# Norm phases of a four-stage network: statistics moved from 512 columns to 4

## The chip, the cores and the metric
The kernel runs on one core of one Trainium2 chip. The metric is the time of one execution in microseconds (us), the median over several. A core has five engines: TensorE (PE in the profile; its weight loads are PEld) for matrix products, VectorE (DVE), ScalarE (ACT), GpSimd (POOL) and SyncE (SP), which here issues the transfers (DMAs). Each runs its own instructions in order; they meet through semaphores. TensorE writes to PSUM, eight banks of 128 partitions x 512 f32 values.

## What is computed
Four sequences of 1024 tokens, 128 features each. Four stages follow each other, each inside `x = layernorm(x + stage(x))`: a latent attention; six layers of windowed attention with a gated feed-forward; a convolution with a gated recurrence and a feed-forward; two more layers of windowed attention with feed-forward. The norms, cut from the reference:

```python
def _layernorm(x, axis=-1, eps=1e-05):
    m = jnp.mean(x, axis=axis, keepdims=True)
    v = jnp.var(x, axis=axis, keepdims=True)
    return (x - m) / jnp.sqrt(v + eps)
...
h = shift_token(x)          # second half of the features comes from the token before
mu = h.mean(-1, keepdims=True)
var = h.var(-1, keepdims=True)
h = (h - mu) / jnp.sqrt(var + 1e-05) * lg + lb
...
def _rmsnorm(x, gamma):
    n = jnp.sqrt(jnp.sum(x * x, axis=-1, keepdims=True))
    return x / jnp.maximum(n, 1e-12) * math.sqrt(x.shape[-1]) * (gamma + 1.0)
```

## The kernel before
Activations stay on the chip with features along the 128 partitions and the 4096 tokens along the free dimension, in the buffers `xa`, `xb`, `xres` and `hn`. The program is a sequence of phases. Each phase is one block in which every engine has its own list of instructions, and `phase_end` closes it with a barrier of all engines. So no work of one phase lies beside work of the next.

`Norm.phase` is one such phase, called 15 times in a run. Eight calls are inner norms, between the attention and the feed-forward of a layer (six layers of the stage L0, two of L1, inside a device loop): kind "layer", two terms of `xb`, the second shifted by a token, with gain and bias, written to `hn`. Four are outer norms, kind "layer", of the sum of `xres` and a second buffer, written to `xa` and again to `xres` (`out2`). Three are RMS norms, kind "rms", in the stage "gru". Two of the outer norms also carry `sp_work`: SyncE loads the weights, the rotation tables and the masks of the next family and waits for them.

The tokens are taken in `CH` = 8 chunks of `HALF` = 512, and the chunks in pairs. For a chunk of a layer norm TensorE multiplies by a centring matrix (L165, one 512-column product per term, stationary the matrix, moving the activations) into PSUM `cen`. ScalarE squares it (L196). TensorE multiplies the squares by `mean`, a matrix with 1/128 everywhere (L173), so each partition of `var` holds the same variances, 512 of them. From them ScalarE makes a first guess of the inverse root, by Ln (L204) and Exp (L210), and VectorE improves it by one Newton step in three operations (L234, L242, L247) and scales the centred chunk (L253). ScalarE applies gain and bias and writes the chunk (L185), or copies it (L188), in a function `finish` that is called for the pair before, behind the squares. For `out2` GpSimd copies each written chunk (L261). An RMS norm has no centring; VectorE holds the mean of squares above a floor (L225) before the Ln.

The order on each engine is written out by hand, pair by pair. Every semaphore starts at `LEAD` = 4, so that waits for chunks before the first pass; the engines add this at the start of the block, VectorE at L218. Buffers in the arena are doubled (`n % 2`), PSUM banks are four deep (`n % 4`). ScalarE's function table is loaded first (L177).

The attention phases are of interest for their shapes: L985 and L1024 are TensorE transposes of 128x128 f32 tiles, L1061 is a 128x128 by 128x128 product in f32 that is accumulated over 4 tiles, L974 a 512-column product. In the profile a product in f32 stands as two records with a load each, a transpose as one.

Of the kernel before, what the change touches and what calls it, by code (L numbers as in the profile page):

```python
# [8 lines left out]
ALU = mybir.AluOpType  # L9
# [38 lines left out]
class Machine:  # L48


    def __init__(self, nc, ctx):
        self.nc, self.ctx = nc, ctx
        self.sems = []
        self.settled = self.sem("settled")
        sb = self.sb
        self.xa = sb("xa", [P, X0 + TOK + PAD])
        self.xb = sb("xb", [P, X0 + TOK])
        self.xres = sb("xres", [P, X0 + TOK])
        self.hn = sb("hn", [P, TOK + HALF])
# [4 lines left out]
        self.mean = sb("mean", [P, P])  # L64
# [33 lines left out]
class Norm:  # L98


    def __init__(self, m):
        self.m = m
        self.sq, at = m.carve(0, [P, 2, HALF])
        self.lnv, at = m.carve(at, [P, 2, HALF])
        self.y0, at = m.carve(at, [P, 2, HALF])
        self.t1, at = m.carve(at, [P, 2, HALF])
        self.t2, at = m.carve(at, [P, 2, HALF])
        self.t3, at = m.carve(at, [P, 2, HALF])
        self.un, at = m.carve(at, [P, 2, HALF])
        self.fl, at = m.carve(at, [P, 2, HALF])  # L110
        self.s_cen = m.sem("norm_centred")
        self.s_sq = m.sem("norm_squared")
        self.s_var = m.sem("norm_variance")
        self.s_floor = m.sem("norm_floored")
# [5 lines left out]
        self.s_un = m.sem("norm_scaled")  # L120
        self.s_out = m.sem("norm_written")

    def phase(self, kind, terms=None, src=None, gain=None, bias=None, out=None, out_at=0, out2=None, sp_work=None):
# [5 lines left out]
        nc, m, s = self.m.nc, self.m, self  # L129
        layer = kind == "layer"  # L130

        ln_scale = 2.0 ** 24
        floor = 1e-24 / P
        eps = NORM_EPS if layer else 0.0
        CH = TOK // HALF
        pairs = [(n, n + 1) for n in range(0, CH, 2)]

        def cen(n):
            return m.psum[:, n % 4, :]

        def var(n):
            return m.psum[:, 4 + n % 4, :]

        def chunk(buf, n, at=X0):
            return buf[:, at + n * HALF:at + (n + 1) * HALF]

        with nc.Block() as block:  # L147
            if sp_work:
                block.sync(sp_work)

            @block.tensor
            def _(pe):
                pe.sem_inc(s.s_cen, LEAD)
                pe.sem_inc(s.s_var, LEAD)
                for pair in pairs:
                    for n in pair:
                        if not layer:
                            break

                        pe.wait_ge(s.s_un, after(n - 4))  # L160
                        for i, (mat, buf, shifted) in enumerate(terms):

                            cut = 1 if shifted and n % 2 == 0 else 0
                            at = X0 + n * HALF + cut - shifted
                            mm = nc.tensor.matmul(cen(n)[:, cut:HALF], mat[:, :], buf[:, at:at + HALF - cut], start=i == 0, stop=True,  # L165
                                                  skip_group_check=True)
                        mm.then_inc(s.s_cen, 1)
                    for n in pair:

                        pe.wait_ge(s.s_sq, after(n))  # L170

                        pe.wait_ge(s.s_t1, after(n - 4))
                        nc.tensor.matmul(var(n), m.mean[:, :], s.sq[:, n % 2, :], start=True, stop=True, skip_group_check=True).then_inc(s.s_var, 1)  # L173

            @block.scalar
            def _(act):
                act.preload_act_table_set("natural_log_exp_and_others")  # L177
                for x in (s.s_sq, s.s_ln, s.s_y0, s.s_out):
                    act.sem_inc(x, LEAD)

                def finish(n):

                    act.wait_ge(s.s_un, after(n))
                    if gain is not None:
                        nc.scalar.activation(chunk(out, n, out_at), s.un[:, n % 2, :], ACT.Identity, scale=gain,  # L185
                                             bias=bias if bias is not None else 0.0).then_inc(s.s_out, 1)
                    else:
                        nc.scalar.activation(chunk(out, n, out_at), s.un[:, n % 2, :], ACT.Copy).then_inc(s.s_out, 1)  # L188

                for pair in pairs:  # L190
                    for n in pair:

                        act.wait_ge(s.s_var, after(n - 2))
                        if layer:
                            act.wait_ge(s.s_cen, after(n))
                        nc.scalar.activation(s.sq[:, n % 2, :], cen(n) if layer else chunk(src, n), ACT.Square).then_inc(s.s_sq, 1)  # L196
                    for n in pair:
                        if n >= 2:
                            finish(n - 2)
                    for n in pair:  # L200

                        act.wait_ge(s.s_var if layer else s.s_floor, after(n))
                        act.wait_ge(s.s_y0, after(n - 2))
                        nc.scalar.activation(s.lnv[:, n % 2, :], var(n) if layer else s.fl[:, n % 2, :], ACT.Ln, scale=ln_scale,  # L204
                                             bias=eps * ln_scale).then_inc(s.s_ln, 1)
                    for n in pair:
                        act.wait_ge(s.s_ln, after(n))

                        act.wait_ge(s.s_t3, after(n - 2))  # L209
                        nc.scalar.activation(s.y0[:, n % 2, :], s.lnv[:, n % 2, :], ACT.Exp, scale=-0.5,  # L210
                                             bias=12 * float(np.log(2.0))).then_inc(s.s_y0, 1)
                for n in pairs[-1]:
                    finish(n)

            @block.vector
            def _(dve):
                for x in (s.s_floor, s.s_t1, s.s_t2, s.s_t3, s.s_un):
                    dve.sem_inc(x, LEAD)  # L218

                def floored(pair):  # L220
                    for n in pair:
                        dve.wait_ge(s.s_var, after(n))

                        dve.wait_ge(s.s_ln, after(n - 2))
                        nc.vector.tensor_scalar(s.fl[:, n % 2, :], var(n), floor, None, ALU.max).then_inc(s.s_floor, 1)  # L225

                if not layer:
                    floored(pairs[0])
                for i, pair in enumerate(pairs):
                    for n in pair:  # L230

                        dve.wait_ge(s.s_y0, after(n))
                        dve.wait_ge(s.s_t2, after(n - 2))
                        nc.vector.scalar_tensor_tensor(s.t1[:, n % 2, :], var(n), eps if layer else floor, s.y0[:, n % 2, :],  # L234
                                                       ALU.add if layer else ALU.max, ALU.mult).then_inc(s.s_t1, 1)
                    if not layer and i + 1 < len(pairs):

                        floored(pairs[i + 1])
                    for n in pair:
                        dve.wait_ge(s.s_t1, after(n))  # L240
                        dve.wait_ge(s.s_t3, after(n - 2))  # L241
                        nc.vector.scalar_tensor_tensor(s.t2[:, n % 2, :], s.t1[:, n % 2, :], -0.5, s.y0[:, n % 2, :],  # L242
                                                       ALU.mult, ALU.mult).then_inc(s.s_t2, 1)
                    for n in pair:
                        dve.wait_ge(s.s_t2, after(n))
                        dve.wait_ge(s.s_un, after(n - 2))
                        nc.vector.scalar_tensor_tensor(s.t3[:, n % 2, :], s.t2[:, n % 2, :], 1.5, s.y0[:, n % 2, :],  # L247
                                                       ALU.add, ALU.mult).then_inc(s.s_t3, 1)
                    for n in pair:
                        dve.wait_ge(s.s_t3, after(n))  # L250

                        dve.wait_ge(s.s_out, after(n - 2))
                        nc.vector.tensor_tensor(s.un[:, n % 2, :], cen(n) if layer else chunk(src, n), s.t3[:, n % 2, :],  # L253
                                                ALU.mult).then_inc(s.s_un, 1)

            if out2 is not None:
                @block.gpsimd
                def _(pool):
                    for n in range(CH):
                        pool.wait_ge(s.s_out, after(n))  # L260
                        nc.gpsimd.tensor_copy(chunk(out2, n, out_at), chunk(out, n, out_at))  # L261
# [1984 lines left out]
```

## Time and profile before

| | us |
|---|---|
| median of 3 runs | 6055.45 |
| lowest, highest | 6046.13, 6065.56 |
| profiled execution, its own time | 6047.62 |
| its span in the trace | 6045.8 |
| busy: TensorE products / loads | 5180.8 / 3176.5 |
| busy: VectorE, ScalarE, GpSimd | 3982.2, 3674.3, 3081.5 |
| mean granted clock of TensorE | 0.937 |

The times below come from one profiled execution. A clock of 1.00 is 2.4 GHz, 0.50 is 1.2 GHz. In the view in order of time, a row merges neighbouring instructions of one form: "x2" with 1.29 us is two instructions, whose durations overlap by a little.

### The profile page before, as it was taken

To read this page: it belongs to the slowest core of one execution; us is meant where nothing else is said; L and a number is where in the kernel's file an instruction comes from. 1 tells how busy PE (TensorE), PEld (TensorE's weight loads), DVE (VectorE), ACT (ScalarE), POOL (GpSimd) and SP (SyncE) were. 2 spreads that over 40 slices of the span, in tenths; PEclk is the share of its full clock that TensorE was granted. 3 is DMA by queue.
4 is the path that set the end of the run, shared out by engine and by line. 5 is a ranking of instruction groups with operands and counts; after the bars stand their busy time and mean duration, and the time that the engine had idled before them with its cause. 6 is when DMAs were issued, how large, how long until landed. Compare 5 with 4: busy or idle time off the path is not lost. (4 is left out here: it accounts for less than half of the span.)

```text
span 6045.8 us, 196293 instructions
## 1 busy us (share of the span) xinstructions
PE 5180.8 (86%) x77434; PEld 3176.5 (53%) x77434; DVE 3982.2 (66%) x5953; ACT 3674.3 (61%) x8150; POOL 3081.5 (51%) x3879
## 2 busy tenths in 40 slices
PE   3888799988998899889988998899974678888887
PEld 1333266646664566456654666466631236645653
DVE  2777577746774677557755776477644558856884
ACT  2666577736774577557764776477632336644663
POOL 0000188817882688458844886388700026624660
PEclk7899899989998999999989999899996789999999
DMA  2100011101110111111110111111100000000000
GB/s 89 29 24 23 31 38 38 38 22 37 38 38 28 31 38 38 34 26 39 38 36 23 38 38 29 30 38 38 34 17 4 0 24 0 0 7 4 0 0 21
DMA packets 151849, 166.12 MB, mean 27 GB/s; under 512 B 47167, under 2 KB 116828, under 8 KB 149468
## 3 DMA queue, kind: packets, MB, share of 16 engines
q1 hardware_dynamic: 151004, 154.43, 9.5%
q8 instruction: 582, 9.54, 0.7%
q14 instruction: 263, 2.15, 0.1%
HBM read 45.07 MB, written 8.39 MB: 9 GB/s over the span
## 5 line engine op out<-in xcount | busy, mean ns | idle before, releaser
L1216 POOL TENSOR_TENSOR arena<-arena 128x1024 f32<-128x1024 f32 x384 | 906.2, 2360 | 618.3 <-DVE arena L1150 367.5
L1134 ACT ACTIVATE arena<-psum 64x256 f32<-64x256 f32 x1536 | 581.8, 379 | 401.5 <-PE psum L1052 388.2
L974 PE MATMUL psum<-arena 128*128 128x512 f32 x1536 | 747.1, 610 | 82.3 <-ACT arena L1079 58.1
L1222 POOL TENSOR_TENSOR arena<-arena,att_rinv 128x1024 f32<-128x1024 f32 x384 | 731.5, 1905 | 30.1
L1165 DVE TENSOR_REDUCE att_mx<-psum 128x8 f32<-128x512 f32 x384 | 265.5, 691 | 646.9 <-PE psum L1015 646.9
L261 POOL COPY xres<-xa 128x512 f32<-128x512 f32 x32 | 19.4, 616 | 1160.4 <-ACT xa L188 1160.4
L314 PE MATMUL psum<-hn,ffn_w 128*114 (+3 forms) x972 | 454.3, 619 | 118.5 <-ACT L332 118.5
L1146 DVE TENSOR_TENSOR arena<-psum,arena 128x1024 f32<-128x1024 f32 x384 | 465.9, 1213 | 99.6 <-ACT arena L1085 99.6
L1150 DVE TENSOR_TENSOR arena<-psum,arena 128x512 f32<-128x512 f32 x768 | 489.9, 678 | 0.0
L1052 PEld LDWEIGHTS psum<-arena 64*64 64x64 f32 x24576 | 398.6, 136 | 157.0 <-issue 156.9
L1061 PE MATMUL psum<-arena 128*128 128x128 f32 x3072 | 458.5, 294 | 19.9 <-ACT arena L1134 19.9
L1681 DVE TENSOR_REDUCE arena<-psum 128x1 f32<-128x512 f32 (+3 forms) x768 | 380.1, 551 | 133.0 <-PE psum L1584 107.6
L1158 DVE TENSOR_REDUCE att_ssq<-arena 128x16 f32<-128x1024 f32 x384 | 463.1, 1206 | 0.0
L1052 PE MATMUL psum<-arena 64*64 64x32 f32 x24576 | 440.7, 221 | 10.3 <-issue 8.4
L985 PE MATMUL psum<-ident,arena 128*128 128x128 f32 x3072 | 421.9, 281 | 25.6 <-POOL arena L1222 25.2
L1227 POOL TENSOR_TENSOR arena<-arena,att_rden 128x512 f32<-128x512 f32 x384 | 401.0, 1044 | 48.7 <-DVE att_rden L1179 48.7
L974 PEld LDWEIGHTS psum<-arena 128*128 128x128 f32 x1536 | 269.0, 196 | 288.9 <-issue 225.6
L1034 PE MATMUL psum<-arena 128*64 128x256 f32 x3072 | 418.1, 393 | 0.0
L1657 ACT ACTIVATE arena<-psum 128x512 f32<-128x512 f32 (+3 forms) x768 | 322.9, 493 | 152.8 <-PE psum L1635 92.7
L1061 PEld LDWEIGHTS psum<-arena 128*128 128x128 f32 x3072 | 383.8, 196 | 55.6 <-ACT arena L1134 21.3
L1085 ACT ACTIVATE arena<-psum 128x1024 f32<-128x1024 f32 x384 | 386.8, 1007 | 14.7 <-PE psum L974 14.6
L1117 ACT ACTIVATE arena<-psum 128x512 f32<-128x512 f32 x384 | 230.5, 600 | 261.8 <-PE psum L1024 260.2
(217 smaller groups left out, 11397.2 us busy)
## 6 DMA issues: line engine op xcount, KB each, us to landing
arena<-arena SPq DMA_DIRECT2D x768, 64.0 KB, 2.0
arena<-arena SPq DMA_DIRECT2D x1536, 32.0 KB, 2.1
arena<-parts SPq DMA_DIRECT2D x384, 32.0 KB
arena<-in_L_wqkv SPq DMA_DIRECT2D x7, 1536.0 KB, 6.6
parts<-arena SPq DMA_DIRECT2D x16, 384.0 KB, 2.9
arena<-in_L_wo SPq DMA_DIRECT2D x7, 512.0 KB, 7.2
arena<-in_rope_L SPq DMA_DIRECT2D x2, 1408.0 KB, 6.1
ffn_w<-in_L_w SPq DMA_DIRECT2D x8, 341.0 KB
```

Source lines behind the costliest of these rows:

```text
L314: nc.tensor.matmul(bank[0:HC[c], c, :], s.w1[:, off[which] + HO[c]:off[which] + HO[c] + HC[c]], m.hn[:, at], start=True, stop=True, skip_g ...
L974: mm = nc.tensor.matmul(ps[:, side, :], s.h[:, tile % NT, :], att.wqkv[:, at:at + GW], start=True, stop=True, skip_group_check=True)
L985: mm = nc.tensor.transpose(bank[:, c * P:(c + 1) * P], s.qkr[:, n % 2, side, c * P:(c + 1) * P], m.ident[:, :])
L1034: mm = nc.tensor.matmul(ps[HD * p:HD * (p + 1), 2, b * GW // 2:(b + 1) * GW // 2], s.h[:, tile % NT, HD * b:HD * (b + 1)], att.wqkv[:, at: ...
L1052: mm = nc.tensor.matmul(ps[out, 5 + p, at:at + 32], v, s.et[rows, c, 32 * b:32 * (b + 1)], start=True, stop=True, skip_group_check=True)
L1061: mm = nc.tensor.matmul(p_wo, att.wo[:, 4 * split(n)[1] + c, :], s.ot[:, c, :], start=c == 0, stop=True, skip_group_check=True)
L1134: ins = nc.scalar.activation(dst, src, ACT.Copy)
L1146: nc.vector.tensor_tensor(s.cos[:, :, :].rearrange("p a (h d) -> p a h d", d=HD), src, tabs[:, :, 0, :].unsqueeze(2).to_broadcast([P, 2, G ...
L1150: ins = nc.vector.tensor_tensor(to[:, :, :, a * H2:(a + 1) * H2], src[:, :, :, (1 - a) * H2:(2 - a) * H2], tabs[:, :, 1, a * H2:(a + 1) * ...
L1158: nc.vector.reduce_sum(s.ssq[:, :], s.sq[:, :].rearrange("p (h d) -> p h d", d=HD), AX_X).then_inc(s.s_squares_summed, 1)
L1216: nc.gpsimd.tensor_tensor(flat(s.qkr[:, n % 2, :, :]), flat(s.cos[:, :, :]), flat(s.sin[:, :, :]), ALU.add).then_inc(s.s_rotated, 1)
L1222: nc.gpsimd.tensor_tensor(qk, qk, s.rinv[:, :].unsqueeze(2).to_broadcast([P, 2 * GH, HD]), ALU.mult).then_inc(s.s_normalised, 1)
```

## The change
The norm turns each chunk by TensorE so that tokens lie along partitions. For a layer norm the centring product does it: the activations are the stationary operand, 128 tokens at a time, and the centring matrix is the moving one. For an RMS norm a transpose does it. A chunk of 512 tokens is then four tiles side by side in one PSUM bank, and the sum of squares of a token is a sum along the free dimension: one VectorE reduction gives 128 x 4 values. Floor, Ln, Exp and the Newton step act on these 4 columns. VectorE scales the turned chunk by them, TensorE transposes the four tiles back, and ScalarE writes from PSUM with gain and bias. A shifted tile at the start of a sequence would reach into the sequence before, so GpSimd prepares four edge tiles. The second output is written by DMAs of SyncE, behind `sp_work`, and SyncE waits for all of them before the barrier. The engines' order is now a software pipeline over single chunks, and `LEAD` is not used here. The matrix `mean` and its load go.

```diff
         self.sq, at = m.carve(0, [P, 2, HALF])
-        self.lnv, at = m.carve(at, [P, 2, HALF])
...
+        self.edge, at = m.carve(at, [P, SEQS, P])
+        self.ssq, at = m.carve(at, [P, 2, self.PER])
+        self.lnv, at = m.carve(at, [P, 2, self.PER])
...
+        def pe_turn(pe, n):
+
+            done(pe, s.s_un, n - 4)
+            for i in range(PER):
+                tile = PER * n + i
+                seq, at = tile // TILES, X0 + tile * P
+                to = turned(n)[:, i * P:(i + 1) * P]
+                if not layer:
+                    mm = nc.tensor.transpose(to, src[:, at:at + P], m.ident[:, :])
+                    continue
+                for k, (mat, buf, shifted) in enumerate(terms):
+                    tokens = buf[:, at - shifted:at - shifted + P]
+                    if shifted and seq and tile % TILES == 0:
+                        pe.wait_ge(s.s_edge, SEQS)
+                        tokens = s.edge[:, seq, :]
+                    mm = nc.tensor.matmul(to, tokens, mat[:, :], start=k == 0, stop=True, skip_group_check=True)
+            mm.then_inc(s.s_turned, 1)
+
+        def pe_back(pe, n):
+            done(pe, s.s_un, n)
+
+            done(pe, s.s_out, n - 4)
+            for i in range(PER):
+                mm = nc.tensor.transpose(back(n)[:, i * P:(i + 1) * P], s.un[:, n % 2, i * P:(i + 1) * P], m.ident[:, :])
+            mm.then_inc(s.s_back, 1)
...
+        def act_guess(act, n):
+            done(act, s.s_sums if layer else s.s_floored, n)
+
+            done(act, s.s_y0, n - 2)
+            nc.scalar.activation(s.lnv[:, n % 2, :], (s.ssq if layer else s.floored)[:, n % 2, :], ACT.Ln, scale=scale,
+                                 bias=eps * scale).then_inc(s.s_ln, 1)
+            done(act, s.s_ln, n)
+
+            done(act, s.s_t3, n - 2)
+            nc.scalar.activation(s.y0[:, n % 2, :], s.lnv[:, n % 2, :], ACT.Exp, scale=-0.5, bias=12 * float(np.log(2.0))).then_inc(s.s_y0, 1)
...
+        def dve_sum(dve, n):
+            done(dve, s.s_sq, n)
+
+            done(dve, s.s_ln, n - 2)
+            done(dve, s.s_t1, n - 2)
+            nc.vector.reduce_sum(s.ssq[:, n % 2, :], heads(s.sq[:, n % 2, :]), AX_X).then_inc(s.s_sums, 1)
+            if not layer:
+                done(dve, s.s_sums, n)
+                nc.vector.tensor_scalar(s.floored[:, n % 2, :], s.ssq[:, n % 2, :], floor, None, ALU.max).then_inc(s.s_floored, 1)
...
+        def dve_scale(dve, n):
+            done(dve, s.s_t3, n)
+
+            done(dve, s.s_back, n - 2)
+            nc.vector.tensor_tensor(heads(s.un[:, n % 2, :]), heads(turned(n)), s.t3[:, n % 2, :].unsqueeze(2).to_broadcast([P, PER, P]),
+                                    ALU.mult).then_inc(s.s_un, 1)
...
+                    if sp_work:
+                        sp_work(sp)
+                    if out2 is not None:
+                        for n in range(CH):
+                            done(sp, s.s_out, n)
+                            sp.dma_start(chunk(out2, n, out_at), chunk(out, n, out_at)).then_inc(s.s_copied, 16)
+                        sp.wait_ge(s.s_copied, 16 * CH)
 
             @block.tensor
             def _(pe):
...
+                for n in range(-3, CH):
+                    step(pe_turn, pe, n + 3)
+                    step(pe_back, pe, n)
...
+                for n in range(-2, CH + 1):
+                    step(act_guess, act, n + 1)
+                    step(act_square, act, n + 2)
+                    step(act_write, act, n - 1)
...
+                for n in range(-1, CH):
+                    step(dve_newton, dve, n)
+                    step(dve_sum, dve, n + 1)
+                    step(dve_scale, dve, n)
+
+            if edges:
                 @block.gpsimd
                 def _(pool):
...
+                    buf = [buf for _, buf, shifted in terms if shifted][0]
+                    nc.gpsimd.memset(s.edge[:, :, 0:1], 0.0).then_inc(s.s_edge, 1)
+                    for seq in range(1, SEQS):
+                        at = X0 + seq * SEQ
+                        nc.gpsimd.tensor_copy(s.edge[:, seq, 1:P], buf[:, at:at + P - 1]).then_inc(s.s_edge, 1)
```

`done(eng, sem, n)` waits until the semaphore shows that chunk n is through (nothing for n below 0), and `step` calls a part only for chunks 0 to 7. `dve_newton` is the three operations of before on 4 columns, each waiting for the one before it; `act_square` and `act_write` are the square and the write of before, from PSUM.

## Rows read from the trace of the kernel before

**Rows 1.** The page, part 1: busy time and share of the span.
```profile
PE 5180.8 (86%) x77434; PEld 3176.5 (53%) x77434; DVE 3982.2 (66%) x5953; ACT 3674.3 (61%) x8150; POOL 3081.5 (51%) x3879
```

**Rows 2.** In order of time: start, us, engine, line, count, idle before and releaser.
```profile
1249.98 1.28 ACT L177 ACT_TABLE_LOAD   x1 [3.59 <-PEq L95]
...
1288.08 1.28 ACT L332 ACT_TABLE_LOAD   x1 [1.40 <-PEq L95]
...
4623.60 1.28 ACT L177 ACT_TABLE_LOAD   x1 [33.66 <-PEq L95]
...
4671.90 1.28 ACT L1945 ACT_TABLE_LOAD   x1 [1.43 <-PEq L95]
...
5889.99 1.28 ACT L177 ACT_TABLE_LOAD   x1 [2.95 <-PEq L95]
...
5929.28 1.28 ACT L332 ACT_TABLE_LOAD   x1 [1.39 <-PEq L95]
...
6002.41 1.28 ACT L177 ACT_TABLE_LOAD   x1 [13.62 <-PEq L95]
...
6038.55 0.36 SPq L2215 DMA_DIRECT2D out_x<-xa  x1
```

**Rows 3.** In order of time, inside the inner norm at 1250.
```profile
1250.44 2.07 PE L165 MATMUL psum<-xb,center_a 128*128 128x512 f32 x2 [2.21 <-DVEq L218]
...
1277.81 1.52 ACT L185 ACTIVATE hn<-arena,ffn_vec 128x512 f32<-128x512 f32 x2 [2.87 <-DVE arena L253]
...
1280.84 1.29 DVE L234 SCALAR_TENSOR_TENSOR arena<-psum,arena 128x512 f32<-128x512 f32 x2 [2.47 <-ACT arena L210]
...
1284.45 1.28 DVE L253 TENSOR_TENSOR arena<-psum,arena 128x512 f32<-128x512 f32 x2
1285.17 1.52 ACT L185 ACTIVATE hn<-arena,ffn_vec 128x512 f32<-128x512 f32 x2 [3.84 <-DVE arena L253]
```

**Rows 4.** In order of time, inside an RMS norm: the third pair's writes.
```profile
4581.35 1.33 ACT L185 ACTIVATE hn<-arena 128x512 f32<-128x512 f32 x2 [7.08 <-DVE arena L253]
```

**Rows 5.** Groups by line: busy us, mean ns of one, idle before.
```profile
L261 POOL COPY xres<-xa 128x512 f32<-128x512 f32 x32 | 19.4, 616 | 1160.4 <-ACT xa L188 1160.4
```

**Rows 6.** TensorE's products in order of time, one attention unit at full clock.
```profile
1202.81 1.16 PE L1061 MATMUL psum<-arena 128*128 128x128 f32 x8
1203.80 0.60 PE L1024 MATMUL psum<-ident,arena 128*128 128x128 f32 x4
...
1206.48 1.09 PE L985 MATMUL psum<-ident,arena 128*128 128x128 f32 x8
1207.41 1.88 PE L974 MATMUL psum<-arena 128*128 128x512 f32 x4
```

**Rows 7.** Loads of L1061 at the lower clock; its products by line.
```profile
1239.87 1.78 PEld L1061 LDWEIGHTS psum<-arena 128*128 128x128 f32 x8 [1.79 <-ACT arena L1134]
...
L1061 PE MATMUL psum<-arena 128*128 128x128 f32 x3072 | 458.5, 294 | 19.9 <-ACT arena L1134 19.9
```

**Rows 8.** Groups by line: a 512-column reduction and two tiny operations.
```profile
L1176 DVE TENSOR_REDUCE att_den<-arena 128x8 f32<-128x512 f32 x384 | 258.6, 673 | 15.9 <-ACT arena L1111 15.9
...
L1688 DVE TENSOR_TENSOR arena<-arena 128x16 f32<-128x16 f32 x16 | 2.8, 174 | 0.6
...
L1091 ACT ACTIVATE att_lnv<-att_ssq 128x16 f32<-128x16 f32 x384 | 83.0, 216 | 45.1 <-POOL att_ssq L1193 40.0
```

**Rows 9.** Stretches: busy us of each engine, then granted clock, DMA share, GB/s.
```profile
1254.00:1280.00 26.00, 20.24 (x44) 7.48 (x43) 14.67 (x24) 15.80 (x28) 0.00 (x0) 1.00 0.00 1
1289.00:1291.00 2.00, 1.58 (x2) 0.77 (x3) 0.00 (x0) 0.36 (x1) 0.00 (x0) 0.50 0.83 221
3753.00:3758.00 5.00, 4.80 (x6) 2.19 (x7) 0.00 (x0) 1.61 (x2) 0.00 (x0) 0.50 0.00 0
```

**Rows 10.** DMA issues: queue, count, KB each, median us to landing.
```profile
arena<-arena SPq DMA_DIRECT2D x1536, 32.0 KB, 2.1
...
arena<-in_L_wqkv SPq DMA_DIRECT2D x7, 1536.0 KB, 6.6
parts<-arena SPq DMA_DIRECT2D x16, 384.0 KB, 2.9
```

More of the change, by code:

```diff
@@ L98 @@
 class Norm:
+    CH = TOK // HALF
+    PER = HALF // P
     def __init__(self, m):
@@ L135, in phase, with turned, back, heads @@
-        CH = TOK // HALF
-        pairs = [(n, n + 1) for n in range(0, CH, 2)]
-        def cen(n):
+        edges = layer and any(shifted for _, _, shifted in terms)
+        scale = 2.0 ** 17
+        eps = P * NORM_EPS if layer else 0.0
+        floor = 1e-24
+        def turned(n):
             return m.psum[:, n % 4, :]
-        def var(n):
+        def back(n):
             return m.psum[:, 4 + n % 4, :]
+        def heads(ap):
+            return ap.rearrange("p (t d) -> p t d", t=PER)
@@ new lines, in act_write @@
+        def act_write(act, n):
+            done(act, s.s_back, n)
+            if gain is not None:
+                nc.scalar.activation(chunk(out, n, out_at), back(n), ACT.Identity, scale=gain,
+                                     bias=bias if bias is not None else 0.0).then_inc(s.s_out, 1)
+            else:
+                nc.scalar.activation(chunk(out, n, out_at), back(n), ACT.Copy).then_inc(s.s_out, 1)
+        def dve_sum(dve, n):
[6 more added lines that the diff above has]
+                nc.vector.tensor_scalar(s.floored[:, n % 2, :], s.ssq[:, n % 2, :], floor, None, ALU.max).then_inc(s.s_floored, 1)
@@ new lines, in dve_newton @@
+        def dve_newton(dve, n):
+            done(dve, s.s_y0, n)
+            done(dve, s.s_t2, n - 2)
+            nc.vector.scalar_tensor_tensor(s.t1[:, n % 2, :], s.ssq[:, n % 2, :], eps if layer else floor, s.y0[:, n % 2, :],
+                                           ALU.add if layer else ALU.max, ALU.mult).then_inc(s.s_t1, 1)
+            done(dve, s.s_t1, n)
+            done(dve, s.s_t3, n - 2)
+            nc.vector.scalar_tensor_tensor(s.t2[:, n % 2, :], s.t1[:, n % 2, :], -0.5 / P, s.y0[:, n % 2, :], ALU.mult, ALU.mult).then_inc(s.s_t2, 1)
+            done(dve, s.s_t2, n)
+            done(dve, s.s_un, n - 2)
+            nc.vector.scalar_tensor_tensor(s.t3[:, n % 2, :], s.t2[:, n % 2, :], 1.5, s.y0[:, n % 2, :], ALU.add, ALU.mult).then_inc(s.s_t3, 1)
@@ L151, in _ @@
             @block.tensor
             def _(pe):
[L153 to L173, printed above, removed]
+                for n in range(-3, CH):
+                    step(pe_turn, pe, n + 3)
+                    step(pe_back, pe, n)
@@ L177, in _ @@
                 act.preload_act_table_set("natural_log_exp_and_others")
[L178 to L211, printed above, removed]
@@ L227, in _ @@
[L227 to L254, printed above, removed]
@@ L1998, in shape_constants @@
     upper = (np.arange(P) >= HD)[:, None]
-    parts = [eye, center, np.where(upper, f(0), center), np.where(upper, center, f(0)), np.full((P, P), 1.0 / P, f)]
+    parts = [eye, center, np.where(upper, f(0), center), np.where(upper, center, f(0))]
     out = {"squares": np.concatenate(parts, 1).astype(f)}
@@ L2103, in _ @@
                 n = 0
-                for dst, src in [(m.ident, 0), (m.center, 1), (m.center_a, 2), (m.center_b, 3), (m.mean, 4)]:
+                for dst, src in [(m.ident, 0), (m.center, 1), (m.center_a, 2), (m.center_b, 3)]:
                     sp.dma_start(dst[:, :], t["squares"][:, src * P:(src + 1) * P]).then_inc(loaded, 16)
```

56 lines of the change are left out of this document (27 added, 29 removed).

## The prediction
> **What bounds the kernel now.** I began with the page. Its first part shows no engine that fills the span: TensorE 86%, the others 51 to 66% [rows 1]. So there is no single bound, and what counts is the stage that the change touches. It touches one function, the norm phase, which is run 15 times between barriers: 8 inner norms (shifted, gain and bias), 4 outer ones (second output) and 3 RMS norms. Nothing of other phases runs beside it, so its whole length is on the path. The second view, ScalarE in order of time, gives these lengths: a norm begins with the table load of L177, and the next phase shows its own first instruction [rows 2]. Inner: 1249.98 to 1288.08 is 38.1 us, the last one 39.3; all eight together 311.5. Outer: 6002.41 to 6038.55 is 36.1; I take that for three of them, and 38.3 for the first, after the latent attention, where TensorE starts at the lower clock (the 2.2 below); 146.6 together. RMS: 4623.60 to 4671.90 is 48.3; the three together 146.4. In sum 604 us, a tenth of the span.
>
> Inside a norm the third view, all engines in order of time, shows a loop of 7.36 us for two chunks, by the write of 1277.81 and that of 1285.17 [rows 3]. It is closed by ScalarE and VectorE taking turns: Ln and Exp of two chunks, then on VectorE four operations on two 512-column chunks each (1280.84 to the fourth at 1284.45, so 1.2 apart), then the write. VectorE waits 2.47 us for the Exp, ScalarE 3.84 for the scaled chunk, while TensorE has nothing to do. In an RMS norm the two engines alternate still worse: ScalarE stands idle 7.08 us before each pair of writes [rows 4], and 48.3 us for 8 chunks is 6.0 a chunk.
>
> **What goes.** Per chunk the statistics were 512 columns wide on every partition, since a product with `mean` had copied the variance to all of them. Ln, Exp and three Newton steps of 0.6 us or so each (1.29 for two, [rows 3]) go over to 4 columns. The mean product (one 512-column product, 2 records of 0.43 apart) goes as well; so do 32 GpSimd copies [rows 5].
>
> **What comes, on TensorE.** In a layer norm each chunk needs 4 tiles x 2 terms = 8 products 128x128 in f32 and 4 transposes back. No row shows these, but the attention has both shapes. The two records per product and one per transpose follow from the counts of L1061 (4 products per unit, 8 records) and L985 (8 transposes, 8 records). In one unit L1061 starts at 1202.81 and what follows it, L1024, at 1203.80: 0.99 for 4 products, 0.25 each. L985 starts at 1206.48, L974 at 1207.41: 0.93 for 8 transposes, 0.115 each [rows 6]. So a chunk costs 8 x 0.25 + 4 x 0.115 = 2.46 us at full clock (turning alone 2.0). Bounds: below, the pure column count of the 512-column product (0.86 us for 512, so 0.215 for 128) gives 2.2; above, load (0.22, that is 1.78 for 8) and product record (0.294) laid end to end [rows 7], 1.03 a product and 0.5 a transpose, give 10.2. I take 2.46, as these rows are the very shape, with a fresh stationary each time. At the lower clock L1061's 8 records took 1.78 [rows 7]: 0.445 a product, and 0.22 a transpose, so 4.4 us a chunk.
>
> The Trainium skill (TensorE: Matmul & The Clock Gate, "What overlaps and what doesn't" under The mechanism) says that a weight load overlaps a running product only when it goes to other rows of the array. By it the product would come near that upper bound. The row speaks against it: 8 loads and 8 records lie within 0.99 us.
>
> **What comes, on VectorE.** A reduction of 512 columns to 4 (0.67 by L1176's), three tiny operations in a row (0.174 by L1688's 16 columns; with the waits on their own results I take 0.2 each), and the scaling from PSUM, 0.68 (1.28 for two, overlapped) [rows 8, 3]: 0.67 + 0.6 + 0.68 = 1.95, or 2.0 with gaps. RMS adds a maximum: 2.2. **On ScalarE:** square 0.60, Ln and Exp 0.216 each [rows 8], write 0.81 (1.52 for two, overlapped; the others are shorter): at most 1.84. Ln and Exp (0.43 and two handovers) of chunk n+1 fit beside the scaling of chunk n, as the order is newton(n), sum(n+1), scale(n). So a layer norm is bound by TensorE at 2.46 per chunk, against 3.68 now, and an RMS norm by VectorE at 2.2 per chunk, against 6.0. For RMS, 8 transposes cost 0.93 at full and about 1.8 at half clock, below 2.2 either way, so the clock there prices at nothing. Bounds of the tiny operations: 0.1 and 0.3 (half of the row and nearly twice it); at 0.3 the layer loop would be 2.3, still hidden by TensorE, and RMS 2.5 (+7 us in all).
>
> **The sum for an inner norm.** Table load to first product 0.46 (1249.98 to 1250.44). TensorE turns three chunks ahead, so up to the end of the last turning it does 8 turnings and 4 transposes back: 8 x 2.0 + 4 x 0.46 = 17.8. The clock begins low: the granted clock is 0.50 in 3753 to 3758, in the norm with the longest low stretch, and 1.00 in 1254 to 1280, where it had risen after 3.5 us [rows 9]; the low stretch costs half of itself, so 1.8 to 2.6, 2.2 on average. Then the last chunk's chain, which nothing hides: square 0.60, sum 0.67, Ln and Exp 0.43, Newton 0.6, scale 0.68, 4 transposes 0.6 (L1024's row), write 0.81, and 8 handovers of about 0.08 (L253's first chunk ends about 1285.13, the write starts 1285.17): 5.0. End of write to the next phase 1.4 (1286.69 to 1288.08). Sum 26.9, taken as 27. Eight: 216, so 95 less. The four chains at the end (backs 4 to 7) follow each other at VectorE's 2.0 and don't add.
>
> **Outer norm.** 0.46 + 17.8 + 4.8 + 1.4, without the low stretch in three of four (each follows a feed-forward at once), and the second output by DMA. The GpSimd copy cost 0.7 after the last write; the DMA of 256 KB is shown by none, it lies between 32 KB in 2.1 us and 384 KB in 2.9 [rows 10]: 2.6. Seven of eight copies are hidden, the last is not. Sum 27.1, the cold one 29.3: 110.6 against 146.6, so 36 less. In two of them the family's loads (L2132 on) stand ahead of the copies on SP's queue and SP waits for them. The largest of them, 1536 KB, lands in 6.6 us by itself [rows 10], and together they are some 3.9 MB, so by these rows they are done 10 to 17 us into the norm; the copies queue behind, catch up (seven of them have until 25), and cost nothing. If that cover went, each us of the loads past the last write would be one lost, at most 5.
>
> **RMS norm.** Table load 1.28, square 0.6, sum and maximum 0.87, Ln and Exp 0.43, handovers 0.4: 3.6 to the first Newton; 8 x 2.2 less the last sum 0.87 = 16.7; back 0.6, write 0.7, handovers 0.25, and 1.4: 23.3, taken as 24. Three: 72 against 146.4, so 74 less.
>
> **Priced at nothing.** The GpSimd edge (one memset, three 127-column copies, below 0.62 each, as a 512-column copy takes 0.616 [rows 5]) is needed by chunk 2, 4 us or more into TensorE's work; uncovered it would be at most 1.9 x 8 = 15. The wait of TensorE for VectorE's semaphore setting (L218) goes: a gain of 0 to 0.4 per norm. One constant's load and four semaphores to clear: under 1 us.
>
> Total 95 + 36 + 74 = 205, with rounding 206. The profiled execution took 6047.6 (span 6045.8), so 5842; the median of the runs shown is 7.9 above it, so I forecast **5849**. No change means within 0.3%, 18 us; a measurement of this kernel can't tell less.
>
> **Rivals.**
> (a) Handovers between VectorE and ScalarE make the layer loop 3.0 us instead of 2.46: the two engines wait for each other through sums and Ln in each round, and now have 11 small links per chunk. For it: VectorE's 2.47 idle in the old loop. Against: each has 0.45 us of slack. 96 chunks x 0.54 = 52 later: 5901. Chance 0.14.
> (b) TensorE never gets its clock in the layer norms. For it: the work comes in short products and transposes instead of 512-column ones, and every inner norm begins at 0.50. Against: 1.00 in 1254 to 1280, with gaps, where the new loop has none [rows 9]. Then a layer norm has 8 x 3.56 + 4 x 0.87 = 32 instead of 20, so 12 us more in twelve (10 where it starts slow): about +135 and RMS unchanged, 5985. Chance 0.05.
> (c) The following Ffn starts at full clock. Its first products at 1289 ran at 0.50 [rows 9], and it costs them some 5 us at half speed, after 12 us in which TensorE had nothing. After the change TensorE would be idle only 3 to 4 us, though thinly busy for 5 before. Nine Ffns x 2.5: 22 less, 5827. Chance 0.25.
> (d) Slower: a load of new weights waits for the running product to end, so that load and product lie end to end in each of the 768 products. At 10.2 us per chunk, layer norms take 8 x 8.2 + 4 x 2.0 + 7 = 81 us instead of 38, +43 x 12 = 516, and RMS (8 x 4.0 + 6 = 38) still saves 31: 6055 + 485 = 6540. It decides from about 0.52 us per product on (205 / 768 products = 0.27 more than 0.25). Against: [rows 6], 0.99 us for 8 records. Chance 0.04. (It is what the rule cited above would bring here.)
> The forecast itself: 0.52 (5849; by itself 5825 to 5875). That the change doesn't do what it says: the 512-wide statistics disappear by the diff, no row is needed.
>
> **Numbers.** Range 5812 to 5915: (c) with a little more gained below, (a) above. (b) and (d) lie out of it. Faster 0.94, same 0.02, slower 0.04.
>
> **What would show it.** A layer norm's steady stretch: writes of successive chunks 2.46 apart with TensorE busy throughout; 2.0 would mean that the product is cheaper, 3.0 is (a), 4.4 with the clock at 0.5 is (b), 10 is (d). RMS writes 2.2 apart. Norm lengths 27, 27 and 24 us from table load to the next phase. The last copy of the second output lands 2.6 us after its issue and is the only thing after the last write. The clock row at the start of each Ffn decides (c). I am wrong if the norms shorten as said and the total does not, or if another phase changes length by more than 1 us a run.

## The result and the profile after

The changed kernel took 5805.6 us (median of 4 runs, 5797.0 to 5814.9), the kernel before 6059.8 (4 runs). The ratio is 0.9584, 95% interval 0.9561 to 0.9607: 254 us less, where 206 were forecast. The sign and the bounds named for each norm held; the size did not, and 5805.6 lies below the stated range (5812 to 5915).

The page, part 1, of the changed kernel, as in [rows 1]:

```profile
span 5801.1 us, 199092 instructions
...
PE 5121.4 (88%) x78922; PEld 3310.7 (57%) x78922; DVE 3881.1 (67%) x6073; ACT 3591.2 (62%) x8150; POOL 3063.2 (53%) x3879
```

The busy times of the engines fell by 18 (GpSimd) to 101 us (VectorE), only TensorE's weight loads rose, by 134, and the span fell by 244.7. So what went is mostly waiting. TensorE has even 1488 more product records.

The norm phases in order of time, one of each kind; these rows answer to [rows 2]:

```profile
1238.49 1.28 ACT L269 ACT_TABLE_LOAD   x1 [3.89 <-PEq L94]
...
1263.80 1.28 ACT L360 ACT_TABLE_LOAD   x1 [1.41 <-PEq L94]
...
4487.95 1.28 ACT L269 ACT_TABLE_LOAD   x1 [34.09 <-PEq L94]
...
4509.43 1.28 ACT L1973 ACT_TABLE_LOAD   x1 [1.42 <-PEq L94]
...
5769.59 1.28 ACT L269 ACT_TABLE_LOAD   x1 [13.65 <-PEq L94]
...
5794.40 0.36 SPq L2243 DMA_DIRECT2D out_x<-xa  x1
```

By these and the like rows of the others:

| kind, count | before | forecast | after | less, all of the kind |
|---|---|---|---|---|
| inner, 8 | 38.9 (mean) | 27 | 24.6 (23.8 to 25.3) | 115 |
| outer, 4 (the last) | 36.1 | 27.1 | 24.8 | 47 |
| RMS, 3 | 48.7 (mean of two) | 24 | 21.4 | 81.6 |

For the other outer norms and the first RMS norm I took the time from their table load to the table load after them, which also holds a stretch that didn't change; the last column is summed from differences. The three sum to 243 of the span's 245 us. So nearly everything happened inside the norms. The feed-forwards behind the eight inner norms took 599.1 us together before and 600.0 after.

TensorE in an inner norm, two products each of two terms; a row of two records is one product:

```profile
1249.54 0.39 PE L177 MATMUL psum<-center_a,xb 128*128 128x128 f32 x2
...
1249.76 0.39 PE L177 MATMUL psum<-center_b,xb 128*128 128x128 f32 x2
...
1249.99 0.39 PE L177 MATMUL psum<-center_a,xb 128*128 128x128 f32 x2
```

They start 0.22 to 0.23 us apart, at full clock (0.50 up to 1243, 0.95 over 1243 to 1258 as it rose there, 1.00 over 1246 to 1258). The period of a chunk, once TensorE also transposes back, is that of the writes:

```profile
1249.35 0.77 ACT L209 ACTIVATE hn<-psum,ffn_vec 128x512 f32<-128x512 f32 x1
...
1251.58 0.77 ACT L209 ACTIVATE hn<-psum,ffn_vec 128x512 f32<-128x512 f32 x1
...
1253.80 0.77 ACT L209 ACTIVATE hn<-psum,ffn_vec 128x512 f32<-128x512 f32 x1
```

That is 2.22 us a chunk, where [rows 3] showed 7.36 for two. TensorE's product and load rows were busy for the whole of 1243 to 1258. Of a layer norm's seven periods only the last four are 2.22: before them TensorE only turns, and VectorE's sums are mostly 1.79 apart. In an RMS norm VectorE sets the period, 1.90 us from one sum to the next, with no idle time before them:

```profile
4495.56 0.69 DVE L220 TENSOR_REDUCE arena<-arena 128x4 f32<-128x512 f32 x1
...
4497.46 0.69 DVE L220 TENSOR_REDUCE arena<-arena 128x4 f32<-128x512 f32 x1
```

The groups by line show how little the narrow statistics cost (busy us, mean ns of one); Ln, Exp and each Newton operation were some 585 to 690 ns before:

```profile
L220 DVE TENSOR_REDUCE arena<-arena 128x4 f32<-128x512 f32 x120 | 82.3, 686 | 116.5 <-ACT arena L193 114.8 <-issue 0.5
...
L204 ACT ACTIVATE arena<-arena 128x4 f32<-128x4 f32 x120 | 24.7, 206 | 3.8
...
L235 DVE SCALAR_TENSOR_TENSOR arena<-arena 128x4 f32<-128x4 f32 x120 | 19.5, 162 | 4.3 <-DVE arena L232 0.2
...
L228 DVE SCALAR_TENSOR_TENSOR arena<-arena 128x4 f32<-128x4 f32 x120 | 18.9, 157 | 7.6 <-ACT arena L204 7.6
```

### The profile page after: what moved, and what is told of

Its sections match the earlier page's. It is cut to its first block and busy times, and to the rows that moved or that the text cites. A ratio compares the mean times of both kernels' runs of the same rounds, so it can differ in the third digit from the quotient of the medians.

```text
span 5801.1 us, 199092 instructions
## 1 busy us (share of the span) xinstructions
PE 5121.4 (88%) x78922; PEld 3310.7 (57%) x78922; DVE 3881.1 (67%) x6073; ACT 3591.2 (62%) x8150; POOL 3063.2 (53%) x3879
## 5 line engine op out<-in xcount | busy, mean ns | idle before, releaser
L493 POOL TENSOR_TENSOR arena<-arena,att_scale_qk 128x352 f32<-128x352 f32 x80 | 71.2, 930 | 1229.1 <-PEq L2175 594.4
```

## Experiments

**The changed kernel again, on the chip of the next three.** 

> The changed kernel once more, beside the next three on the same chip. Expected: ratio to the kernel before 0.958 to 0.960 (5806 of 6060 us), norm lengths from table load to the next phase 23.8 to 25.3 us (inner) and 21.4 (RMS), as in its first profile.

Measured: 5809.2 us, ratio 0.960 (0.9582 to 0.9617). Inner norms 197.1 us in all (196.7 in the first profile), RMS 21.4. The mean inner norm repeats to 0.1 us (24.6 both times) though single ones spread from 23.8 to 25.3, so mean lengths can be compared between kernels where totals are uncertain by 10 us. The spread comes with the low clock at the start of a norm, which ended 2.9 to 6.1 us after the first product in the first profile; half of that is 2.2 us in the mean, as forecast.

**Is it the width or the order? The order alone.** The change does two things at once: it makes the statistics narrow and it rewrites the engines' order. Old layout, new order:

```diff
-                for pair in pairs:
-                    for n in pair:
...
+                for n in range(-2, CH + 2):
+                    step(act_ln, act, n + 1)
+                    step(act_square, act, n + 2)
+                    step(act_exp, act, n + 1)
+                    step(act_write, act, n - 2)
...
+                for n in range(-1, CH + 1):
+                    step(dve_floor, dve, n + 1)
+                    step(dve_t1, dve, n)
+                    step(dve_scale, dve, n - 1)
+                    step(dve_t2, dve, n)
+                    step(dve_t3, dve, n)
...
+                for n in range(-3, CH):
+                    step(pe_variance, pe, n + 1)
+                    step(pe_centre, pe, n + 3)
```

> The kernel before with its old layout (512-column statistics, product with the mean matrix, GpSimd copies), but each engine's order rewritten as a pipeline over single chunks, three ahead, and without the semaphore lead. It computes the same. Theory A (most of the gain comes from breaking up the alternation of ScalarE and VectorE, width matters less): a chunk then costs what its busiest engine needs, TensorE 3 x 0.857 = 2.6 us or VectorE 4 x 0.6 = 2.5, so an inner norm takes about 28 us instead of 38.9, an outer 27 instead of 36, an RMS norm (5 x 0.6 = 3.1 a chunk) 32 instead of 49: about 170 us less than before, 5885. Theory B (the gain is due to the four-column statistics): with the old width the engines stay tied, 3.4 us or more a chunk, less than 60 us gained, above 5995.

Measured: 5959.8 us, ratio 0.9847 (0.983 to 0.9865), 90 us less than before. Inner norms 33.8 us (mean), two RMS norms 41.0. Between the two theories. In order of time, TensorE's centring products in a norm of this kernel:

```profile
1263.65 1.13 PE L157 MATMUL psum<-xb,center_a 128*128 128x512 f32 x2 [0.44 <-DVE arena L220]
...
1266.33 1.02 PE L157 MATMUL psum<-xb,center_a 128*128 128x512 f32 x2
...
1269.68 1.12 PE L157 MATMUL psum<-xb,center_a 128*128 128x512 f32 x2 [0.61 <-DVE arena L220]
```

2.68 and 3.35 apart, 3.0 a chunk: the product waits for the scaling (L220), which frees its bank.

**The same, two chunks ahead instead of three.** In TensorE's loop `pe_centre(n + 2)` takes the place of `pe_centre(n + 3)`.

> The kernel order_only with the centring product two chunks ahead instead of three, so that it no longer waits for the scaling of the chunk just before. Expected if that wait caused order_only's 3.0 us per chunk (TensorE idle 0.44 to 0.61 us at L157): 2.7 a chunk, inner norms 31.5 us instead of 33.8, the total about 35 us below order_only, 5925. If the three 512-column products, four VectorE and four ScalarE operations are tied for another reason: no change, 5960.

Measured: 6026.7 us, ratio 0.9955 (0.9938 to 0.9971). It got slower than order_only by 67 us instead of faster by 35. In order of time:

```profile
1267.20 0.60 ACT L170 ACTIVATE arena<-psum 128x512 f32<-128x512 f32 x1 [1.18 <-PE psum L157]
...
1267.85 1.12 PE L164 MATMUL psum<-arena,mean 128*128 128x512 f32 x2 [0.75 <-ACT arena L170]
...
1270.79 0.60 ACT L170 ACTIVATE arena<-psum 128x512 f32<-128x512 f32 x1 [1.18 <-PE psum L157]
```

The wait for the scaling is gone, but now the square waits for the centring product and the mean product behind it on TensorE waits for the square: 3.59 us a chunk. The edit took one wait away and put a longer one in its place, so what the first one cost by itself is still not shown. Whether another order would bring the old layout below 3.0 was not tried.

**The layout alone.** New layout, but the order by pairs as before:

```diff
-                for n in range(-2, CH + 1):
-                    step(act_guess, act, n + 1)
-                    step(act_square, act, n + 2)
-                    step(act_write, act, n - 1)
+                for p in range(0, CH + 2, 2):
+                    for part, n in ((act_square, p), (act_square, p + 1), (act_write, p - 2), (act_write, p - 1),
+                                    (act_guess, p), (act_guess, p + 1)):
+                        step(part, act, n)
...
-                for n in range(-1, CH):
+                for p in range(0, CH, 2):
+                    for part in (dve_sum, dve_newton, dve_scale):
+                        for n in (p, p + 1):
+                            step(part, dve, n)
```

TensorE likewise turns a pair and transposes the pair before it back.

> The changed kernel's layout (tokens along partitions, four-column statistics, transposes back, second output by DMA), but each engine's order put back to pairs of chunks, one stage after the other, as in the kernel before. It computes the same. Theory A (the narrow statistics carry the gain, since they shorten the tie of ScalarE and VectorE whatever the order): the round for a pair is two guesses 0.9, Newton 0.8, two scalings 1.25, transpose back 0.7, two writes 1.4, about 5.0 us, 2.5 a chunk: inner norms 27 us, RMS 25, the total 25 to 35 us above the changed kernel, 5840. Theory B (the order carries it, as order_only's 90 us less could suggest): the engines alternate again, 3.5 us a chunk, inner norms 34 us or more, the total above 5900.

Measured: 5820.2 us, ratio 0.9615 (0.9599 to 0.9631). Inner norms 26.3 us, RMS 22.3 to 22.8. Theory A, with less to lose than it said. ScalarE in order of time:

```profile
1248.81 0.60 ACT L193 ACTIVATE arena<-psum 128x512 f32<-128x512 f32 x1 [1.19 <-PE psum L177]
...
1253.25 0.60 ACT L193 ACTIVATE arena<-psum 128x512 f32<-128x512 f32 x1 [1.19 <-PE psum L177]
```

4.44 us for a pair is 2.22 a chunk, the changed kernel's own period: even with the coarse order the statistics are short enough that ScalarE waits for TensorE. The order is worth 1.6 us per inner norm and 1.1 per RMS norm. In an inner norm that is the end: from the last sum to the next phase it takes 6.9 to 7.6 us, in the changed kernel mostly 5.4. In the totals the two intervals overlap. So with the narrow layout in place the order brings some 11 us, and without it 90. The layout brings 234 us with the old order (6054 to 5820) and some 150 with the new one (5960 to 5809). The gains do not add, as they would not if both remove the same alternation. Two things were not separated: both variants also lack the semaphore lead, and the new layout drops the product with `mean` together with the wide statistics.

**What bounds a layer norm: the products.** `enumerate(terms + terms)` with `start=k % 2 == 0` issues each pair of products twice.

> The changed kernel with each centring product issued twice (the second pair starts the sum anew, so the values are the same). Theory A (TensorE bounds a layer norm; a 128x128 f32 product costs 0.222 us at full clock): 8 more products make 1.78 us a chunk, period 4.0 us, layer norms 14 us longer plus the low-clock stretch, RMS norms unchanged; about 180 us in all. By the 0.25 of the prediction it would be 2.0 a chunk and 200 us. Theory B (something else bounds it and products are partly hidden): well below 100 us.

Measured (one run): 5980.4 us; in the profile the inner norms took 308.8 us in all, 14.0 each more than in the changed kernel's second profile, RMS norms unchanged at 21.4 to 21.5. VectorE's sums:

```profile
1280.11 0.69 DVE L220 TENSOR_REDUCE arena<-arena 128x4 f32<-128x512 f32 x1 [2.26 <-ACT arena L193]
...
1284.12 0.69 DVE L220 TENSOR_REDUCE arena<-arena 128x4 f32<-128x512 f32 x1 [2.26 <-ACT arena L193]
```

4.01 us a chunk, 1.79 more for 8 products, 0.223 each. TensorE bounds a layer norm, and the product's price is settled, 0.222 and not 0.25.

**What bounds an RMS norm: VectorE.** Three more tiny operations ahead of the Newton step, results unused:

```diff
+            for j, (to, by) in enumerate([(s.u1, s.ssq), (s.u2, s.u1), (s.u3, s.u2)]):
+                if n or j:
+                    dve.wait_ge(s.s_shadow, 3 * n + j)
+                nc.vector.scalar_tensor_tensor(to[:, n % 2, :], by[:, n % 2, :], 0.5, s.y0[:, n % 2, :], ALU.mult, ALU.mult).then_inc(s.s_shadow, 1)
```

> The changed kernel with three more tiny VectorE operations per chunk (4 columns, each waiting for the one before, results unused). Theory A (an RMS norm is bound by VectorE, 1.90 us a chunk, a layer norm by TensorE, 2.22, with VectorE needing 1.78): each RMS chunk costs 0.58 more, an RMS norm 4.6 us more; a layer norm's chunk rises only to 2.36, 1 us per norm. Theory B (handovers bound both): a layer norm's chunk also rises by the full 0.58, 4.6 us per norm.

Measured (one run): 5826.6 us. RMS norms 24.9 us, 3.4 to 3.5 more than in the changed kernel, inner norms 26.1, 1.5 more. In an inner norm the sums are 2.16 apart from the second on, so the period did not rise above 2.22; the 1.5 lie at its start, which VectorE now paces, and at its end. In an RMS norm the sums are now 2.36 apart:

```profile
4507.54 0.68 DVE L224 TENSOR_REDUCE arena<-arena 128x4 f32<-128x512 f32 x1
...
4509.90 0.69 DVE L224 TENSOR_REDUCE arena<-arena 128x4 f32<-128x512 f32 x1
```

0.46 more for three, 0.15 a tiny operation, where 0.19 was expected. Theory A as to which engine bounds which norm; the size expected for RMS (4.6) was too large by that price.

**The last copy of the second output.** GpSimd copies `out2` as before, after `done(pool, s.s_out, n)`, and the DMAs go.

> The changed kernel with the second output copied by GpSimd as before, instead of by DMA. Theory A (the last DMA stands uncovered, 2.3 us, where GpSimd's last copy takes 0.62): each of the four outer norms is 1.6 us shorter, 6 us in all. Theory B (GpSimd's copies slow VectorE or ScalarE, or come late): outer norms as long or longer.

Measured (one run): 5800.7 us. In the last outer norm the last write ends at 5790.13 and the next phase begins at 5792.24, 2.1 us later; in the changed kernel 3.8 us lie between (5790.56 to 5794.40). Of the three others, up to the next table load, two took 1.4 to 2.0 us less than in the changed kernel; the first, which starts at the lower clock, was within 1 us of it. No slowing of VectorE: the writes stay 2.22 apart. Theory A in the last norm: the DMA part of the change costs 1.7 us there; the total of one run can't show 6.

**The clock behind a norm.** Filler products into a bank that is free:

```diff
+        def pe_fill(pe, n):
+            for i in range({CH - 3: 5, CH - 2: 2, CH - 1: 3}[n]):
+                nc.tensor.matmul(turned(n + 3)[:, 0:P], m.center[:, :], m.ident[:, :], start=True, stop=True, skip_group_check=True)
```

> The changed kernel with filler products on TensorE (centre matrix by identity, 5, 2 and 3 of them after the transposes back of chunks 5, 6 and 7, into a PSUM bank that is free), in all 15 norms. Theory A (the clock falls because TensorE is thinly busy at the end of a norm; rival (c) of the prediction was right in kind and failed on that thin end): the next phase starts at a granted clock of 1.00, each of the nine feed-forwards is 2 to 2.5 us shorter, 15 to 22 us in all, 5787. Theory B (the 2.7 us between phases drop the clock anyway): feed-forwards as long as now (75.7 us), total within 3 us of the changed kernel or a little above.

Measured: 5786.5 us, ratio 0.956 (0.9543 to 0.9577), 23 us below the changed kernel beside it; in the profiled executions 11 lie between them (the filled one was the slowest of its four). The feed-forwards behind the inner norms took 587.5 us together instead of 599.8, the norms themselves the same (197.2). Stretches of the changed kernel, at the end of the norm and the start of the feed-forward (busy us per engine, then granted clock, DMA share, GB/s):

```profile
1258.00:1261.00 3.00, 1.33 (x11) 0.85 (x10) 2.37 (x6) 2.68 (x6) 0.00 (x0) 1.00 0.00 0
1261.00:1264.00 3.00, 0.57 (x4) 0.33 (x4) 0.00 (x0) 1.17 (x3) 0.00 (x0) 0.62 0.00 0
...
1266.00:1268.00 2.00, 2.00 (x4) 0.79 (x3) 0.00 (x0) 0.67 (x1) 0.00 (x0) 0.50 0.99 401
```

and of the filled one:

```profile
1261.00:1264.00 3.00, 2.62 (x20) 2.05 (x19) 1.25 (x5) 2.26 (x4) 0.00 (x0) 1.00 0.00 0
1264.00:1266.00 2.00, 0.00 (x0) 0.00 (x0) 0.00 (x0) 0.70 (x1) 0.00 (x0) 1.00 0.00 0
1266.00:1268.00 2.00, 1.37 (x3) 0.63 (x4) 0.00 (x0) 0.70 (x2) 0.00 (x0) 1.00 0.86 197
...
1876.00:1879.00 3.00, 2.52 (x3) 1.08 (x4) 0.00 (x0) 0.77 (x2) 0.00 (x0) 0.50 0.91 299
```

Here the clock stays at 1.00 across 2.9 us of an idle TensorE, where it had fallen to 0.50 before. But it does so behind four of the nine norms only. Behind the other five, as in the last row (behind the second norm), it still falls by the end of the idle time: its mean over the first 4 us of those feed-forwards is 0.60 to 0.67, against 0.50 to 0.53 in all nine of the changed kernel. So the fillers help, by 12 us in the eight feed-forwards, and Theory A holds in part. They also shorten the idle time (2.9 us instead of 3.6), and no run separates that from the fuller end before it.

**Less for TensorE.** From chunk 2 on GpSimd prepares the input, and a tile needs one product:

```diff
+                        if not shift:
+                            nc.gpsimd.tensor_tensor(to, chunk(one, n), chunk(two, n), ALU.add).then_inc(s.s_mixed, 1)
+                            continue
+                        cut, at = int(n % 2 == 0), X0 + n * HALF
+                        nc.gpsimd.tensor_copy(to[0:HD, :], one[0:HD, at:at + HALF]).then_inc(s.s_mixed, 1)
+                        nc.gpsimd.tensor_copy(to[HD:P, cut:HALF], two[HD:P, at + cut - 1:at + HALF - 1]).then_inc(s.s_mixed, 1)
```

> The changed kernel, but from chunk 2 on GpSimd prepares the input in the arena (adds the two terms of an outer norm; copies the plain and the shifted half of an inner one), so TensorE turns a tile with one product instead of two. Theory A (TensorE's 2.22 us per chunk is what bounds a layer norm): TensorE needs 4 x 0.222 + 4 x 0.111 = 1.33, VectorE becomes the bound at 1.78, six chunks x 0.44 = 2.6 us less in each of 12 norms, about 30 us, 5776. Theory B (GpSimd is slower than that, two 64-partition copies above 1 us each, or slows VectorE on the shared memory): inner norms at 2.2 a chunk or more, nothing gained, 5806 or above.

Measured: 5790.0 us, ratio 0.9567 (0.955 to 0.9583), 19 us less. Inner norms 23.2 us, 1.45 less each where 2.6 were expected. In an inner norm, VectorE's sums and one of its tiny operations; below them its tiny operations in the last outer norm, beside GpSimd's additions:

```profile
1244.01 0.38 DVE L238 SCALAR_TENSOR_TENSOR arena<-arena 128x4 f32<-128x4 f32 x1
...
1248.40 0.69 DVE L230 TENSOR_REDUCE arena<-arena 128x4 f32<-128x512 f32 x1
...
1250.10 0.69 DVE L230 TENSOR_REDUCE arena<-arena 128x4 f32<-128x512 f32 x1
...
5758.02 7.44 POOL L300 TENSOR_TENSOR arena<-xres,xa 128x512 f32<-128x512 f32 x6 [59.22 <-issue]
...
5762.08 0.90 DVE L238 SCALAR_TENSOR_TENSOR arena<-arena 128x4 f32<-128x4 f32 x1 [0.51 <-ACT arena L214]
...
5763.02 1.25 DVE L242 SCALAR_TENSOR_TENSOR arena<-arena 128x4 f32<-128x4 f32 x1
...
5764.30 1.18 DVE L245 SCALAR_TENSOR_TENSOR arena<-arena 128x4 f32<-128x4 f32 x1
```

The period fell from 2.22 to 1.70, now VectorE's; Theory A, in the steady part. But it had been 2.22 in four periods and not in six, which leaves 2.1 of the 2.6. While GpSimd works, VectorE is slower: the operation of 0.16 takes 0.38 at 1244.01, its mean over all norms is 0.197 instead of 0.157. And in five of the eight inner norms the last sum lies 5.9 us before the next phase instead of 5.4. In the outer norms Theory B holds: three tiny operations take 3.3 us beside the additions, and the last outer norm takes 25.7 us, 0.9 more than in the changed kernel.

**All three together.** Premix, fillers after the transposes back of chunks 4 to 7, the last chunk of `out2` by GpSimd.

> The changed kernel with premix, with filler products after the transposes back of chunks 4 to 7, and with the last chunk of the second output copied by GpSimd (the seven before it by DMA). If the three are independent: 19 us (premix), 15 to 22 (fill) and 5 (last copy, 1.3 us in each of four outer norms) below the changed kernel, 5765. If premix leaves TensorE too thinly busy for the clock (its stretch after the last transposes back was at 0.68, the next feed-forward at 0.57) and the filler doesn't repair that: 5785.

Measured: 5772.7 us, ratio 0.953 (0.9515 to 0.9546). Inner norms 22.8 us, feed-forwards 590.3 in all. It beats both kernels: 282 us below the one before on the same chip, and by the ratios (0.953 against 0.958 and 0.960) some 33 to 42 us below the changed one. That is 8 us above the 5765 expected if the three gains added. Its clock stayed at 1.00 through the first 4 us of three of the nine feed-forwards.

## Why the prediction missed

The bounds were right: a layer norm's loop is set by TensorE, an RMS norm's by VectorE. Every rival but the forecast's own mechanism is out. (a) The layer loop is 2.22 us, not 3.0. (b) The clock was 1.00 in the loop. (d) 0.222 us a product, where one load lasts 0.19 or more for each of its two records, means that the loads lie under the products. The Trainium skill's rule (TensorE: Matmul & The Clock Gate, The mechanism), by which they overlap only for different rows of the array, does not hold for this case; the measurement decides. (c) The feed-forwards still started at 0.50. The rival had named the thin end of the norm as what spoke against it, and the fillers support that, but not alone: with them the clock still fell behind five of nine norms.

The total missed by 43 us of 254, by terms that were all sized on the same side:

1. **The price of a product, 0.25.** This is the step that failed first. It was read as the time from L1061's first row to the first of the next group, 0.99 for 4 products [rows 6]. That holds 0.1 us at the start of the group, where the first record lasts 0.38 us and the others 0.28. The loads of the same unit, in order of time before, were to be read instead:

```profile
1202.81 0.97 PEld L1061 LDWEIGHTS psum<-arena 128*128 128x128 f32 x8
```

   Less the last load's own 0.19, 7 spacings in 0.78 us are 0.111 each, 0.222 a product, as measured. The 0.215 that I set as a lower bound was nearly the truth. With 64 products up to the last turning the term was 1.8 us too large per layer norm, 21 in twelve.
2. **Table load to first product, 0.46.** It is 0.04 in the inner norm of the changed kernel (1238.49 to 1238.53), 0.18 in the last outer one. The old one waited for VectorE to set its semaphores (L218 in [rows 3]); I saw the wait, bounded it by 0 to 0.4 and priced it at nothing. 0.3 to 0.4 in twelve norms is some 5 us.
3. **VectorE's period in RMS norms, 2.2.** It is 1.90. The sum was that of durations, 0.67 + 0.17 + 0.6 + 0.68 = 2.12, rounded up; but successive independent operations overlap (in the changed kernel's inner norm a sum starts at 1245.91 and lasts 0.69, the scaling starts at 1246.52). By their starts, sum and maximum take 0.80, the scaling 0.61 and the three Newton operations 0.49. With the rounding of 23.3 to 24 it makes 7.5 us in three.
4. **The end of a norm.** Last turning to last write was forecast at 5.0 in an inner norm and 4.8 in an outer one, and came out at 4.8 and 4.7 (1257.55 to 1262.39, 5785.90 to 5790.56). The DMA's tail was forecast at 4.0 up to the next phase (2.6 + 1.4) and measured 3.8.

The shorter end makes some 2.5 us in twelve. Together these are some 36 of the 39 us by which the fall of the profiled span exceeds the sum (245 against 206). The other 4 or 5 lie between profiled executions and medians: the 7.9 us added for the old kernel were 2.7 for the changed one (5805.6 against 5802.9).

So the mechanism held, and the mis-sized term that weighs most is the product's: 0.25 forecast, 0.222 measured, 21 of the 39 us.

The range was too narrow at its lower end because I let it rest on the rival (c) and not on the terms: my own lower bound of the product (0.215) alone would have taken 12 x 64 x 0.035 = 27 us off, and that with the 0.4 of each start gives 5817 by itself, 5810 with the RMS term.

The reason that the prediction gave for the gain also needs an addition. It named both the narrow statistics and the new order. The four kernels of layout and order show that the new layout alone brings the layer loop to TensorE's bound; there the new order only shortens the end.

## What to carry to other kernels

Where two engines alternate on a chain of wide operations, first try to make the chain narrow; here a plain order was then nearly as good as a fine one. Read the price of an instruction from the spacing within a group, at the engine row that repeats most regularly, and not from one group's start to the next's. When a bound moves onto TensorE, look also at how the phase ends: ten filler products kept the start of the next phase at full clock in four of nine places here, and shortened the low stretch in the others. Before work goes to GpSimd, see what VectorE does at that time.

## What was not expected of the hardware

- The granted clock survived 2.8 to 2.9 us of a fully idle TensorE behind four norms of the filled kernel, where TensorE had been busy nearly up to it, and fell in that time behind the five others. In the changed kernel its mean was 0.62 over 1261 to 1264, where TensorE had been busy 1.33 of the 3 us before (rows above), but 1.00 over 1873 to 1876, at the end of the next norm, with TensorE busy 0.66 of those 3 us. What decides it stays open.
- VectorE's 4-column operations took 0.38 and 0.48 us beside a GpSimd copy, 0.90 to 1.25 us beside GpSimd additions that take 1.27 us each, and 0.16 without either.
- An f32 product of 128 columns costs nearly the same per column as one of 512 (0.222 against 0.857 us, 1.04 times as much per column), with a fresh 128x128 stationary each time.
